# The output bias of a routed feed-forward block: added onto the residual by VectorE between tiles instead of by GpSimd in one piece

## The chip, the core and the metric

The kernel runs on one core of a Trainium2 chip. A core has five engines, each with its own instruction queue: TensorE (PE, matrix products; its weight loads are shown as PEld), VectorE (DVE), ScalarE (ACT), GpSimd (POOL) and SyncE (SP, which here only issues transfers). They work on the on-chip memory SBUF, TensorE writes its sums to PSUM, and they wait for each other by semaphores. The metric is the device time of one execution in microseconds (us), lower is better.

## The reference, cut to what matters

For each of 8 batches `b`, with 512 rows `x[b]` of 512 values and an expert `e = itok[b]`:

```python
h = gelu(x[b] @ Wi[e] + bi[e])             # 512 x 2048, exact gelu
o = h @ Wo[e] + bo[e]                      # 512 x 512
r = o + x[b]                               # the residual
y = (r - mean(r)) * rsqrt(var(r) + 1e-12)  # over the 512 values of a row
y = y * gamma[e] + beta[e]
out[b] = y with its neighbouring values turned by the angles theta[b], phi[b]
```

All values are float32. The change concerns `bo`: it is a vector of 512 values, the same for each row, and has to be added once to each of the 512 x 512 values of `r`.

## The kernel before, in words

TensorE multiplies numbers of a shortened float32 format, so each float32 operand is split into a high part (ScalarE rounds it) and a low part (VectorE subtracts the high part from the original), and each product is made of three matmuls: high by high, high by low, low by high (`three_products`, L245 to L250). The hidden dimension of 2048 is cut into 16 tiles of 128. A tile's weights (128 x 1024: its part of `Wi` and of `Wo`) lie in one of 4 slots. For tile t of a batch

- SP loads `w_raw` (L180), ScalarE rounds it to `w_high` (L348), VectorE makes `w_low` (L461, `low_w`);
- TensorE makes the tile's hidden values in 12 matmuls into `h_bank` (`sum_hidden`); it waits for `w_low` of that tile through the semaphore `w_split`;
- ScalarE applies gelu (L353) and rounds (`h_high`, L356), VectorE makes `h_low` (L466, `low_h`);
- TensorE adds the tile's share to the four row blocks of 128 rows in `row_bank`, 12 matmuls (`add_tile`). This is done two tiles late (`LAG = 2`), so TensorE's order is: hidden of tile t, shares of tile t-2, hidden of tile t+1, and so on.

TensorE's order within a batch is thus 32 groups of 12 matmuls, 384 in all. At the end of a batch come the shares of the last two tiles, and then the first two tiles of the next batch in a row. These need the next batch's `x` split as well: four `x_low` operations on VectorE (L455), behind the last `low_h` of the batch.

The finishing of a batch's rows is done during the next batch. VectorE first takes the four row blocks out of PSUM and adds the residual (`take_rows`, L473; it needs the residual with the bias on it), and then, between the tiles of the next batch, finishes one row block in each group of four tiles: moments behind the group's first tile, two scaled copies (L489) behind the second, rotation and result (L499, L506) behind the third, nothing behind the fourth. GpSimd makes the reciprocal standard deviation of each block (L621, L623), and issues the store (L630) when the block's result is there.

The order on VectorE and GpSimd is the order of the code. VectorE, for tile t: `low_h(t)`, `low_w(t + 2)`, one finishing step, and then the next tile. GpSimd, for a batch (`batch`, L661): finish row blocks 0 and 1 of the former batch, add the bias (`add_bias`, L632: four additions of 128 x 512, L637), finish row blocks 2 and 3, make the tables for this batch (`make_tables`: four products of L652 and two sums of L657, out of `param`, which holds gamma, beta and bo of the batch's expert, and of the angles). In the last batch the tables come directly behind the bias.

SP loads the residual (`x_residual`, L190) and `param` (L194) of a batch in its fifth tile or so. Batch 0 and batch 7 are written out; batches 1 to 6 are one loop on each engine.

Of the kernel before, what the change touches and what calls it, by code (L numbers as in the profile page):

```python
# [1 line left out]

# [9 lines left out]
ALU = mybir.AluOpType  # L30
# [9 lines left out]
def build(nc, xT, x_rows, experts, angles, weights, biases, params, out):  # L40

    BATCHES, _, KC, S = xT.shape
    E, TILES, _, TILE_W = weights.shape
    SB = x_rows.shape[2]
# [6 lines left out]
    with ExitStack() as ctx:  # L51
        def sb(name, shape, dt):
            return ctx.enter_context(nc.sbuf_tensor(name, shape, dt))

        def sem(name):
            return ctx.enter_context(nc.semaphore(name))
# [5 lines left out]
        x_residual = sb("x_residual", [P, SB, H], F32)  # L62
        param = sb("param", [P, 3, H], F32)
# [51 lines left out]
        residual_landed = sem("residual_landed")  # L115
        param_landed = sem("param_landed")
# [21 lines left out]
        residual_ready = sem("residual_ready")  # L138
# [26 lines left out]
        def is_first(n):  # L165

            return isinstance(n, int) and n == 0
# [279 lines left out]
        def _(dve):  # L447
# [3 lines left out]
            def low_x(b, chunks=range(KC)):  # L451
                for k in chunks:

                    dve.wait_ge(x_high_ready, KC * b + k + 1)
                    dve.tensor_tensor(x_low[:, k, :], x_raw[:, k, :], as_f32(x_high[:, k, :]),  # L455
                                      ALU.subtract).then_inc(x_split, 1)

            def low_w(b, t, slot):

                dve.wait_ge(w_high_ready, TILES * b + t + 1)  # L460
                dve.tensor_tensor(w_low[:, slot, :], w_raw[:, slot, :], as_f32(w_high[:, slot, :]),  # L461
                                  ALU.subtract).then_inc(w_split, 1)

            def low_h(b, t, slot):
                dve.wait_ge(h_high_ready, TILES * b + t + 1)
                dve.tensor_tensor(h_low[:, slot, :], hidden[:, slot, :], as_f32(h_high[:, slot, :]),  # L466
                                  ALU.subtract).then_inc(h_split, 1)

            def take_rows(b, s):

                dve.wait_ge(residual_ready, b + 1)
                dve.wait_ge(rows_summed, SB * b + s + 1)
                dve.tensor_tensor(rows[:, s, :], row_bank[:, s, :], x_residual[:, s, :],  # L473
                                  ALU.add).then_inc(rows_taken, 1)
# [36 lines left out]
            def reduce_angles():  # L511
# [19 lines left out]
                for i, part in enumerate((part1, part2, part3)):  # L531
# [8 lines left out]
                dve.tensor_scalar(to_cos[:], to_cos[:], -1.0, float(np.pi / 2), ALU.mult, ALU.add) \  # L540
                    .then_inc(angles_ready, 1)

            def batch(b, former, last=False):

                if former is not None:
                    for s in range(SB):
                        take_rows(former, s)
                for group in range(GROUPS):
                    for j in range(RING):
                        t = group * RING + j  # L550
                        if t < LAG:
                            low_w(b, t + LAG, (j + LAG) % RING)
                        low_h(b, t, j)
                        if LAG <= t < EARLY:
                            low_w(b, t + LAG, (j + LAG) % RING)
                        if former is not None and j in finish:
                            finish[j](former, group)
                        if is_first(b) and t == LAG:
                            reduce_angles()
                        if t == TILES - 2 and not last:  # L560
                            low_w(b + 1, 0, 0)
                if not last:
                    low_x(b + 1)
                    low_w(b + 1, 1, 1)
# [32 lines left out]
            b = BATCHES - 1  # L597
# [17 lines left out]
        @block.gpsimd  # L615
        def _(pool):
            def make_rstd(b, s):

                n = SB * b + s + 1
                pool.wait_ge(moments_ready, n)  # L620
                pool.tensor_tensor(var_eps[:, s:s + 1], moments[:, s, 1:2], epsilon[:], ALU.add).then_inc(eps_added, 1)  # L621
                pool.wait_ge(eps_added, n)
                pool.tensor_tensor(rstd[:, s:s + 1], var_eps[:, s:s + 1], minus_half[:], ALU.pow) \  # L623
                    .then_inc(rstd_ready, 1)

            def finish_rows(b, s):

                make_rstd(b, s)
                pool.wait_ge(normalized, SB * b + s + 1)
                pool.dma_start(out[b, s], result[:, s, :]).then_inc(stored, 16)  # L630

            def add_bias(b):  # L632

                pool.wait_ge(param_landed, 16 * (b + 1))
                pool.wait_ge(residual_landed, 16 * (b + 1))
                for s in range(SB):
                    op = pool.tensor_tensor(x_residual[:, s, :], x_residual[:, s, :], param[:, 2, :],  # L637
                                            ALU.add)
                op.then_inc(residual_ready, 1)

            def make_tables(b):

                def by_four(ap):
                    return ap.rearrange("p (j four) -> p j four", four=4)

                def turn(four):
                    return four[:, bass.ds(b, 1), :].to_broadcast([P, H // 4, 4])

                for to, which, four in ((beta_direct[:], 1, cos4), (beta_crossed[:], 1, sin4),
                                        (gain_direct[:, copy_of(b), :], 0, cos4),  # L650
                                        (gain_crossed[:, copy_of(b), :], 0, sin4)):
                    op = pool.tensor_tensor(by_four(to), by_four(param[:, which, :]), turn(four),  # L652
                                            ALU.mult)
                op.then_inc(beta_scaled, 1)
                pool.wait_ge(beta_scaled, b + 1)
                for i in range(2):
                    op = pool.tensor_tensor(pairs(shift[:, copy_of(b), :])[:, :, i], pairs(beta_direct[:])[:, :, i],  # L657
                                            pairs(beta_crossed[:])[:, :, 1 - i], ALU.add)
                op.then_inc(tables_ready, 1)

            def batch(b, former):  # L661
                if former is not None:
                    for s in range(SB // 2):
                        finish_rows(former, s)
                add_bias(b)
                if copy_of(b):
                    make_tables(b)
                if former is not None:
                    for s in range(SB // 2, SB):
                        finish_rows(former, s)  # L670
                if not copy_of(b):
                    make_tables(b)

                if former is None:
                    pool.sem_inc(result_free, 1)
                else:
                    pool.wait_ge(stored, 16 * SB * (former + 1))
                    pool.sem_inc(result_free, 1)

            pool.memset(epsilon[:], LN_EPS)  # L680
            pool.memset(minus_half[:], -0.5).then_inc(constant_ready, 1)

            pool.wait_ge(trig_ready, 1)
            by_angle = lambda ap: ap.rearrange("p b (a two) -> p (b a) two", two=2)
            for i in range(2):
                pool.tensor_copy(by_angle(cos4[:])[:, :, i], cosine[:])
                op = pool.tensor_scalar(by_angle(sin4[:])[:, :, i], sine[:], float(2 * i - 1), None, ALU.mult)
            op.then_inc(constant_ready, 1)
            pool.wait_ge(constant_ready, 2)
            batch(0, None)  # L690
            with pool.Fori(1, BATCHES - 1) as b:
                batch(b, b - 1)
            batch(BATCHES - 1, BATCHES - 2)

            def shift_shared(s):

                pool.wait_ge(rows_scaled, s + 1)
                pool.tensor_tensor(result[:, s, :], unshifted[:, s, :], shift[:, copy_of(BATCHES - 1), :],
                                   ALU.add).then_inc(rows_shifted, 1)

            for s in range(SB - 1):
                make_rstd(BATCHES - 1, s)
                pool.wait_ge(centred, s + 1)
                pool.tensor_tensor(minus_crossed[:, s, :], minus_centred[:, s, :],
                                   gain_crossed[:, copy_of(BATCHES - 1), :], ALU.mult).then_inc(crossed_ready, 1)
                if s > 0:
                    shift_shared(s - 1)
            make_rstd(BATCHES - 1, SB - 1)
            shift_shared(SB - 2)
# [32 lines left out]
```

## Time and profile before

| what | value |
| --- | --- |
| time, median of 3 runs | 724.72 us (724.67, 724.72 and 726.45) |
| profiled execution: span from first to last instruction | 724.4 us |
| the two shorter runs beside that span | 0.3 us more |
| TensorE busy | 705.5 us, 97% |
| VectorE busy | 439.5 us, 61% |
| ScalarE busy | 328.0 us, 45% |
| GpSimd busy | 165.0 us, 23% |
| TensorE granted clock, mean | 0.992 of full |

The busy times add up each engine's instructions. A matmul's record overlaps the next one's: its length is 0.39 us, but one starts every 0.23 us. The engine whose work is on the path that sets the end is found with the chain of waits, and a wait's cost in time is best read from when instructions start.

### The profile page before, as it was taken

What the parts mean: (1) busy time and instruction counts of PE and PEld (TensorE: products, weight loads), DVE (VectorE), ACT (ScalarE), POOL (GpSimd) and SP (SyncE); (2) the same over time, 40 slices, a digit from 0 to 9 for tenths busy, and PEclk for the clock granted to TensorE, in tenths of its full rate; (3) what the DMA queues carried; (4) which work ended last, traced back from release to release, by engine and by line L of the source; (5) the groups of instructions that cost most, each with busy time, mean ns of one, the idle gap of its engine ahead of it and who ended that gap; (6) DMA issues with size and microseconds to landing.
All of it is one profiled execution on the core that took longest, in us unless ns stands there. A gap on an engine that the chain in (4) does not pass through costs nothing.

```text
span 724.4 us, 9277 instructions
## 1 busy us (share of the span) xinstructions
PE 705.5 (97%) x3086; PEld 579.1 (80%) x3086; DVE 439.5 (61%) x550; ACT 328.0 (45%) x432; POOL 165.0 (23%) x188
## 2 busy tenths in 40 slices
PE   7999999999999999999999999999999999999993
PEld 4888888788887888878888788887888878888882
DVE  4443374746856478465775648656585665845658
ACT  5544454344444454434454444543454444544342
POOL 0160010302303042030410304112041310504506
PEclk9999999999999999999999999999999999999997
DMA  7534235253253433534244352544336353353201
GB/s 261 192 112 150 88 117 203 99 168 125 87 206 124 162 101 109 210 101 163 98 167 156 117 168 91 203 140 121 130 102 226 101 163 112 106 220 111 72 15 58
DMA packets 28752, 98.83 MB, mean 136 GB/s; under 512 B 3522, under 2 KB 3650, under 8 KB 27714
## 3 DMA queue, kind: packets, MB, share of 16 engines
q1 hardware_dynamic: 26210, 90.79, 37.5%
q0 software_dynamic: 2240, 7.34, 2.6%
q10 hardware_dynamic: 288, 0.52, 0.2%
q8 instruction: 7, 0.11, 0.1%
q14 instruction: 7, 0.06, 0.0%
HBM read 90.25 MB, written 8.39 MB: 136 GB/s over the span
## 4 chain that ended last, share of the span: by engine, by line
PE 91%; DVE 6%; ACT 1%; issue 1%; DMA 1%; SPq 0%; DVEq 0%
PE h_bank L248 16%; PE h_bank L249 15%; PE h_bank L250 15%; PE row_bank L249 15%; PE row_bank L250 15%; PE row_bank L248 15%; DVE w_low L461 4%; ACT w_high L348 1%; DMA w_raw<-weights_dram 1%; DVE stats L479 0%; DVE rows L473 0%; DVE turned_rows L590 0%; DMA expert<-experts_dram 0%; DVE result L506 0%; DVE w_low L568 0%
## 5 line engine op out<-in xcount | busy, mean ns | idle before, releaser
L461 DVE TENSOR_TENSOR w_low<-w_raw,w_high 128x1024 fp32r<-128x1024 f32 x126 | 177.4, 1408 | 152.2 <-ACT w_high L348 151.7
L248 PE MATMUL h_bank<-x_high,w_high 128*128 128x512 f32 x512 | 200.8, 392 | 5.6 <-DVE w_low L461 3.1
L348 ACT CAST w_high<-w_raw 128x1024 fp32r<-128x1024 f32 x126 | 132.6, 1052 | 160.4 <-PE row_bank L250 159.5
L249 PE MATMUL h_bank<-x_low,w_high 128*128 128x512 f32 x512 | 199.9, 390 | 0.0
L250 PE MATMUL h_bank<-x_high,w_low 128*128 128x512 f32 x512 | 199.7, 390 | 0.0
L248 PE MATMUL row_bank<-w_high,h_high 128*128 128x512 f32 x512 | 199.2, 389 | 0.0
L249 PE MATMUL row_bank<-w_low,h_high 128*128 128x512 f32 x512 | 199.2, 389 | 0.0
L250 PE MATMUL row_bank<-w_high,h_low 128*128 128x512 f32 x512 | 199.2, 389 | 0.0
L353 ACT ACTIVATE hidden<-h_bank,bias 128x512 f32<-128x512 f32 x128 | 88.2, 689 | 206.9 <-PE h_bank L250 206.8
L466 DVE TENSOR_TENSOR h_low<-hidden,h_high 128x512 fp32r<-128x512 f32 x128 | 90.5, 707 | 115.9 <-ACT h_high L356 114.9
L248 PEld LDWEIGHTS h_bank<-x_high,w_high 128*128 128x128 f32 x512 | 96.5, 188 | 28.7 <-DVE w_low L461 5.6
L250 PEld LDWEIGHTS h_bank<-x_high,w_low 128*128 128x128 f32 x512 | 96.5, 189 | 20.2
L249 PEld LDWEIGHTS h_bank<-x_low,w_high 128*128 128x128 f32 x512 | 96.6, 189 | 19.8
L248 PEld LDWEIGHTS row_bank<-w_high,h_high 128*128 128x128 f32 x512 | 96.1, 188 | 20.0
L250 PEld LDWEIGHTS row_bank<-w_high,h_low 128*128 128x128 f32 x512 | 96.1, 188 | 19.9
L249 PEld LDWEIGHTS row_bank<-w_low,h_high 128*128 128x128 f32 x512 | 96.1, 188 | 19.9
L356 ACT CAST h_high<-hidden 128x512 fp32r<-128x512 f32 x128 | 79.4, 621 | 4.1
L630 POOL DMA_DIRECT2D out_dram<-result x28 | 16.8, 598 | 264.9 <-DVE result L506 264.9
L621 POOL TENSOR_TENSOR var_eps<-moments,epsilon 128x1 f32<-128x1 f32 x32 | 13.5, 421 | 252.7 <-DVE moments L482 252.7
L637 POOL TENSOR_TENSOR x_residual<-x_residual,param 128x512 f32<-128x512 f32 x32 | 41.9, 1341 | 4.1 <-DMA param<-params_dram 4.0
L455 DVE TENSOR_TENSOR x_low<-x_raw,x_high 128x512 fp32r<-128x512 f32 x32 | 38.0, 1245 | 3.7 <-ACT x_high L343 3.7
L499 DVE TENSOR_TENSOR direct<-direct,crossed 128x256 f32<-128x256 f32 x58 | 22.8, 435 | 0.0
(47 smaller groups left out, 255.9 us busy)
## 6 DMA issues: line engine op xcount, KB each, us to landing
w_raw<-weights_dram SPq DMA_DIRECT2D x126, 512.0 KB, 3.4
x_residual<-x_rows_dram SPq DMA_DIRECT2D x8, 1024.0 KB, 5.9
x_raw<-xT_dram SPq DMA_DIRECT2D x30, 256.0 KB, 4.8
out_dram<-result POOLq DMA_DIRECT2D x28, 256.0 KB, 2.4
param<-params_dram SPq DMA_DIRECT2D x8, 768.0 KB, 7.9
w_raw<-weights_dram SPq DMA_DIRECT2D x4, 256.0 KB, 5.1
out_dram<-result SPq DMA_DIRECT2D x4, 256.0 KB, 2.0
x_raw<-xT_dram ACTq DMA_DIRECT2D x2, 256.0 KB, 3.6
```

What stands on the lines that cost most here:

```text
L248: pe.matmul(bank, s_high, m_high, start=first, stop=False)
L249: pe.matmul(bank, s_high, m_low, start=False, stop=False)
L250: return pe.matmul(bank, s_low, m_high, start=False, stop=last)
L348: act.copy(w_high[:, slot, :], w_raw[:, slot, :]).then_inc(w_high_ready, 1)
L353: act.activation(hidden[:, slot, :], h_bank[:, slot, :], ACT.Gelu, bias=bias[:, bass.ds(TILES * e + t, 1)]).then_inc(hidden_ready, 1)
L356: act.copy(h_high[:, slot, :], hidden[:, slot, :]).then_inc(h_high_ready, 1)
L455: dve.tensor_tensor(x_low[:, k, :], x_raw[:, k, :], as_f32(x_high[:, k, :]), ALU.subtract).then_inc(x_split, 1)
L461: dve.tensor_tensor(w_low[:, slot, :], w_raw[:, slot, :], as_f32(w_high[:, slot, :]), ALU.subtract).then_inc(w_split, 1)
L466: dve.tensor_tensor(h_low[:, slot, :], hidden[:, slot, :], as_f32(h_high[:, slot, :]), ALU.subtract).then_inc(h_split, 1)
L499: op = dve.tensor_tensor(pairs(direct[:])[:, :, i], pairs(direct[:])[:, :, i], pairs(crossed[:])[:, :, 1 - i], ALU.add)
L630: pool.dma_start(out[b, s], result[:, s, :]).then_inc(stored, 16)
L637: op = pool.tensor_tensor(x_residual[:, s, :], x_residual[:, s, :], param[:, 2, :], ALU.add)
```

## The change: who adds the bias, and when

VectorE adds the bias, one row block (128 x 512) at a time: behind tiles 9, 11, 13 and 15 of the batch, as the last thing of the tile. The semaphore `residual_ready` now counts row blocks, not batches. GpSimd's four additions are gone; its `make_tables` got a wait for `param`, which `add_bias` had done for it. Nothing else is changed (the file is 18 lines shorter, so line numbers in the rows of the changed kernel are lower: L529 is the addition, L437 `x_low`, L443 `w_low`, L448 `h_low`, L471 the scaled copies, L636 and L641 the tables, L612, L614 and L621 the finishing on GpSimd).

```diff
             def take_rows(b, s):
 
-                dve.wait_ge(residual_ready, b + 1)
+                dve.wait_ge(residual_ready, SB * b + s + 1)
                 dve.wait_ge(rows_summed, SB * b + s + 1)
...
+            def add_bias(b, s):
+
+                dve.wait_ge(param_landed, 16 * (b + 1))
+                dve.wait_ge(residual_landed, 16 * (b + 1))
+                dve.tensor_tensor(x_residual[:, s, :], x_residual[:, s, :], param[:, 2, :],
+                                  ALU.add).then_inc(residual_ready, 1)
...
                             reduce_angles()
+                        if t >= TILES // 2 and j % 2:
+                            add_bias(b, (t - TILES // 2) // 2)
                         if t == TILES - 2 and not last:
                             low_w(b + 1, 0, 0)
...
-            def add_bias(b):
-
-                pool.wait_ge(param_landed, 16 * (b + 1))
-                pool.wait_ge(residual_landed, 16 * (b + 1))
-                for s in range(SB):
-                    op = pool.tensor_tensor(x_residual[:, s, :], x_residual[:, s, :], param[:, 2, :],
-                                            ALU.add)
-                op.then_inc(residual_ready, 1)
...
             def make_tables(b):
...
+                pool.wait_ge(param_landed, 16 * (b + 1))
...
                         finish_rows(former, s)
-                add_bias(b)
                 if copy_of(b):
                     make_tables(b)
```

On GpSimd, in the loop over batches 1 to 6, this stood in a row before, from the store of row block 1 to the moments of row block 2:

```order
L630 DMA out_dram<-result 128x512
L634 ISA
L637 TENSOR_TENSOR x_residual<-x_residual,param 128x512 [waits residual_landed,param_landed]
L637 TENSOR_TENSOR x_residual<-x_residual,param 128x512 x3
L620 REGISTER_ALU
L621 TENSOR_TENSOR var_eps<-moments,epsilon 128x1 [waits moments_ready]
```

And now, the same place:

```order
L621 DMA out_dram<-result 128x512
L611 REGISTER_ALU
L612 TENSOR_TENSOR var_eps<-moments,epsilon 128x1 [waits moments_ready]
L614 TENSOR_TENSOR rstd<-var_eps,minus_half 128x1 [waits eps_added]
L621 ISA [waits normalized]
```

The four additions are gone from between the two, and no other operation has come in their place.

On VectorE, the end of the loop's body, from the scaled copies behind tile 13 to the last `w_low`, before (the first `w_low` here is tile 0 of the next batch, the second its tile 1):

```order
L489 SCALAR_TENSOR_TENSOR crossed<-rows,moments,gain_crossed 128x512
L466 TENSOR_TENSOR h_low<-hidden,h_high 128x512 [waits h_high_ready]
L499 TENSOR_TENSOR direct<-direct,crossed 128x256 [waits scaled]
...
L461 TENSOR_TENSOR w_low<-w_raw,w_high 128x1024 [waits w_high_ready]
L466 TENSOR_TENSOR h_low<-hidden,h_high 128x512 [waits h_high_ready]
L454 ISA
L455 TENSOR_TENSOR x_low<-x_raw,x_high 128x512 [waits x_high_ready]
...
L460 REGISTER_ALU
L461 TENSOR_TENSOR w_low<-w_raw,w_high 128x1024 [waits w_high_ready]
```

And now:

```order
L471 SCALAR_TENSOR_TENSOR crossed<-rows,moments,gain_crossed 128x512
L529 TENSOR_TENSOR x_residual<-x_residual,param 128x512 [waits residual_landed,param_landed]
L448 TENSOR_TENSOR h_low<-hidden,h_high 128x512 [waits h_high_ready]
L481 TENSOR_TENSOR direct<-direct,crossed 128x256 [waits scaled]
...
L443 TENSOR_TENSOR w_low<-w_raw,w_high 128x1024 [waits w_high_ready]
L448 TENSOR_TENSOR h_low<-hidden,h_high 128x512 [waits h_high_ready]
L529 TENSOR_TENSOR x_residual<-x_residual,param 128x512 [waits residual_landed,param_landed]
L436 ISA
L437 TENSOR_TENSOR x_low<-x_raw,x_high 128x512 [waits x_high_ready]
...
```

One addition stands ahead of `h_low` of tile 14, and one between `h_low` of tile 15 and the four `x_low`; the other two stand likewise behind the scaled copies of tile 9 and behind the `w_low` that is made in tile 11.

## Rows read from the trace of the kernel before

**Rows 1.** The page: the chain that ended last, share of the span by engine.
```profile
PE 91%; DVE 6%; ACT 1%; issue 1%; DMA 1%; SPq 0%; DVEq 0%
```

**Rows 2.** Waits of PE: engine, line, releaser: us in total, times, longest.
```profile
PE h_bank L248 <- DVE w_low L461: 3.1, 6, 0.5
```

**Rows 3.** Windows: batches 1 to 6, batch 7; busy us (instructions), clock, DMA share, GB/s.
```profile
98.07:625.25 527.18, 524.12 (x2305) 432.05 (x2304) 332.60 (x405) 238.04 (x312) 115.78 (x132) 1.00 0.41 140
625.25:712.07 86.82, 86.82 (x385) 71.86 (x383) 53.70 (x75) 37.77 (x49) 26.56 (x28) 1.00 0.29 100
```

**Rows 4.** Timeline, PE, tile 9 of batch 2: start us, us, engine, line, operation.
```profile
229.27 0.39 PE L250 MATMUL row_bank<-w_high,h_low 128*128 128x512 f32 x1
230.16 0.50 PE L248 MATMUL h_bank<-x_high,w_high 128*128 128x512 f32 x1 [0.50 <-DVE w_low L461]
230.50 0.39 PE L249 MATMUL h_bank<-x_low,w_high 128*128 128x512 f32 x1
```

**Rows 5.** Timeline, DVE, the same place.
```profile
225.35 4.76 DVE L461 TENSOR_TENSOR w_low<-w_raw,w_high 128x1024 fp32r<-128x1024 f32 x1 [1.64 <-ACT w_high L348]
```

**Rows 6.** Timeline, POOL, the same place: the four additions, merged into one row.
```profile
223.98 5.04 POOL L637 TENSOR_TENSOR x_residual<-x_residual,param 128x512 f32<-128x512 f32 x4
```

**Rows 7.** Timeline, DVE, from batch 2 to batch 3.
```profile
267.94 5.49 DVE L455 TENSOR_TENSOR x_low<-x_raw,x_high 128x512 fp32r<-128x512 f32 x4
273.36 1.21 DVE L461 TENSOR_TENSOR w_low<-w_raw,w_high 128x1024 fp32r<-128x1024 f32 x1
...
276.88 1.21 DVE L461 TENSOR_TENSOR w_low<-w_raw,w_high 128x1024 fp32r<-128x1024 f32 x1
```

**Rows 8.** Timeline, POOL, from batch 2 to batch 3: the tables.
```profile
267.42 1.51 POOL L652 TENSOR_TENSOR gain_direct<-param,cos 128x512 f32<-128x512 f32 x1
268.89 1.49 POOL L652 TENSOR_TENSOR gain_crossed<-param,sin 128x512 f32<-128x512 f32 x1
270.45 2.43 POOL L657 TENSOR_TENSOR shift<-beta_direct,beta_crossed 128x256 f32<-128x256 f32 x2
```

**Rows 9.** Line L455 (x_low) in 92:94.5, then 267.5:273: count, min/median/max ns, starts.
```profile
L455 DVE TENSOR_TENSOR x_low<-x_raw,x_high x4: 682/682/684, 92.2 to 94.0; 128x512 fp32r<-128x512 f32 x4
...
L455 DVE TENSOR_TENSOR x_low<-x_raw,x_high x4: 1332/1428/1530, 267.9 to 272.1; 128x512 fp32r<-128x512 f32 x4
```

**Rows 10.** Timeline, PE: first matmul of tile 2 in batch 3, of tile 15 in batch 7.
```profile
279.26 0.39 PE L248 MATMUL h_bank<-x_high,w_high 128*128 128x512 f32 x1
...
698.69 0.39 PE L248 MATMUL h_bank<-x_high,w_high 128*128 128x512 f32 x1
```

**Rows 11.** Timeline, DVE: behind tiles 9, 11 and 13 of batch 2.
```profile
238.83 0.74 DVE L489 SCALAR_TENSOR_TENSOR crossed<-rows,moments,gain_crossed 128x512 f32<-128x512 f32 x1
240.13 0.69 DVE L466 TENSOR_TENSOR h_low<-hidden,h_high 128x512 fp32r<-128x512 f32 x1 [0.55 <-ACT h_high L356]
...
251.03 0.69 DVE L466 TENSOR_TENSOR h_low<-hidden,h_high 128x512 fp32r<-128x512 f32 x1 [1.90 <-ACT h_high L356]
...
261.89 0.69 DVE L466 TENSOR_TENSOR h_low<-hidden,h_high 128x512 fp32r<-128x512 f32 x1 [0.55 <-ACT h_high L356]
```

**Rows 12.** Timeline, DVE, batch 7: `w_low` of tiles 9 and 15, and the end.
```profile
664.62 1.90 DVE L461 TENSOR_TENSOR w_low<-w_raw,w_high 128x1024 fp32r<-128x1024 f32 x1 [1.59 <-ACT w_high L348]
...
697.26 1.22 DVE L461 TENSOR_TENSOR w_low<-w_raw,w_high 128x1024 fp32r<-128x1024 f32 x1 [1.63 <-ACT w_high L348]
...
705.76 0.69 DVE L473 TENSOR_TENSOR rows<-row_bank,x_residual 128x512 f32<-128x512 f32 x1 [1.99 <-PE row_bank L250]
```

**Rows 13.** Timeline, batch 7: POOL's additions; PE's first matmul of tile 9.
```profile
662.84 6.08 POOL L637 TENSOR_TENSOR x_residual<-x_residual,param 128x512 f32<-128x512 f32 x4
...
668.77 0.39 PE L248 MATMUL h_bank<-x_high,w_high 128*128 128x512 f32 x1
```

**Rows 14.** Tile `param`: SP's issues (min/median/max ns, first and last start), time to landing.
```profile
L194 SPq DMA_DIRECT2D param<-params_dram x8: 332/333/333, 26.1 to 640.2; - x8
...
DMA to landing us min/median/max: 7.8/7.9/8.9
```

## The prediction

> **What bounds the kernel now.** I read the chain of waits first: TensorE holds 91% of it [rows 1], so a change elsewhere can only move the end where TensorE waits. The waits of TensorE come second. Outside the first 10 us there is one group: it waits six times for VectorE's `w_low`, 3.1 us in total, 0.5 us at most [rows 2]. Third, the windows by batch: batches 1 to 6 take 527.18 us for 6 x 384 matmuls, batch 7 takes 86.82 us from its first matmul to the start of its 384th, with the granted clock at 1.00, its upper level of 2.4 GHz, in both [rows 3]. So without a wait a matmul starts every 86.82 / 383 = 0.2267 us, a batch needs 384 x 0.2267 = 87.05 us, and six need 522.28 us. The six batches lose 527.18 - 522.28 = 4.90 us, or 0.82 us each.
>
> Fourth, the timeline at one of the six places. TensorE's last matmul ahead of tile 9 of batch 2 starts at 229.27, the next is shown at 230.16 and the one behind it at 230.50 [rows 4]. From 229.27 to 230.50 two steps of 0.2267 would take 0.45; 1.23 are taken, so 0.78 are lost here, more than the 0.50 that the wait shows. The list of waits therefore undersizes the loss: it counts 3.1 us, the starts give 4.90, and I go by the starts.
>
> What makes `w_low` late: it starts at 225.35 and takes 4.76 us [rows 5], where an undisturbed one takes 1.22 [rows 12]. It ends at 230.11. GpSimd's four bias additions run from 223.98 for 5.04 us [rows 6], 1.26 each, that is to 229.02. So VectorE's operation arrives 0.11 us into the second addition and comes to its end 1.09 us behind the fourth, nearly its whole own length: it stood still for three additions. In batch 7 the same four additions run from 662.84 [rows 13], `w_low` arrives at 664.62 and takes only 1.90 [rows 12], and tile 9 starts on time at 668.77. There the two engines took turns.
>
> The Trainium skill ("SBUF — State Buffer", section "Who interferes with whom") says that a VectorE instruction with two SBUF inputs and a GpSimd instruction that reads SBUF exclude each other, and that the one that started first holds the port to the end of its instruction. By that alone `w_low` would wait only for the rest of the second addition, be done by some 227.6, and TensorE would not wait at tile 9 at all: by the rule the change would give nothing back (724.7), by the row 4.9 us (719.8). The measured 4.76 us decide: here one VectorE operation stood behind three GpSimd operations in a row.
>
> **The change part by part.**
>
> *GpSimd's four additions go.* In the loop nothing takes their place, so from 223.98 until row block 2 GpSimd has nothing to run beside `w_low` of tile 9. That then ends at 225.35 + 1.22 = 226.57, about 2.9 us before TensorE can use it (229.27 + 0.23 = 229.50). Next late is nothing: the tiles around have their `w_low` as early. Gain: 6 x 0.82 = 4.90 us. The lower bound is what the waits show, 3.1 us. In batches 0 and 7 TensorE lost nothing at these additions, so nothing is to be had there.
>
> *VectorE's additions behind tiles 9, 11 and 13.* The nearest row for one 128x512 addition out of SBUF alone is `x_low` without GpSimd beside it: 0.68 us, one every (94.0 - 92.2) / 3 = 0.60 us [rows 9]. Behind tile 9 the second scaled copy starts at 238.83 and takes 0.74, and `h_low` starts at 240.13 after 0.55 us of idleness [rows 11]; the addition fills that gap and moves `h_low` by 0.05 us or so. Its cover is large: the shares of a tile are added two tiles later. Behind tile 13 the gap is the same 0.55, behind tile 11 it is 1.90. Cost nothing; if the cover went, 0.05 us a batch. The new waits cost nothing either: `param` is issued at the latest at 640.2 in batch 7, 15 us into the batch, and lands in 8.9 us at most [rows 14], while tile 9 comes after some 50 us; the residual is issued just ahead of it.
>
> *The addition behind tile 15.* This is the one place with a price. It goes ahead of the four `x_low`, and these run beside GpSimd's tables: they take 5.49 us in all [rows 7], 1.33 to 1.53 each instead of 0.68 [rows 9]. One thing that one sees in the rows: they end with GpSimd's work, one VectorE operation behind each GpSimd operation. `gain_direct`, `gain_crossed` and the two `shift` sums end at 268.93, 270.38 and, the last, 272.88 [rows 8], and the last `x_low` ends at 267.94 + 5.49 = 273.43. So the addition takes the first `x_low`'s turn, every `x_low` moves by one turn, and the last one falls behind the tables' end, where a turn costs 0.60. The queue behind it (the `x_low`, `w_low` of tile 1, four `take_rows`, `w_low` of tile 2) is then 0.60 us late. Its tightest user is tile 2: its `w_low` ends at 276.88 + 1.21 = 278.09 [rows 7], TensorE's first matmul of the tile starts at 279.26 [rows 10], a margin of 1.17. How much margin is needed shows in batch 7: `w_low` of tile 15 ends at 697.26 + 1.22 = 698.48 [rows 12], its matmul starts at 698.69 [rows 10], and with this 0.21 the batch ran at its full rate. So 1.17 - 0.21 = 0.96 us of delay are free, and 0.60 fit. From batch 0 to batch 1 no tables run, and the margin is larger. Bounds: below, nothing (no instruction goes away at this place, so there is no gain); above, a contended turn of up to 1.53, which is 0.57 over the free 0.96, 6 x 0.57 = 3.4 us. I take 0, by the row of the uncontended `x_low`, since the fifth operation runs after the tables.
>
> *Batches 0 and 7.* In batch 0 the tables start earlier by the four additions, with as much beside them as these had. In batch 7 the tables move ahead into the place of the additions, from 662.84, and meet `w_low` of tile 9 at 664.62. Taking turns as in the former rows, it takes some 1.9 us and is early. The addition behind tile 15 of batch 7 is covered by the wait of `take_rows` for TensorE, 1.99 us ahead of 705.76 [rows 12]. Cost nothing; the upper bound is a rival below.
>
> Sum: 724.4 (the profiled span) - 4.90 + 0 = 719.5 us of span. The median of the runs, 724.72, stands 0.3 us above that span, and I add the same: **719.8 us**.
>
> **The rivals.**
>
> *The boundary takes part of it back.* The delay ahead of tile 2 is a contended turn (between 1.43, the median, and 1.53) and not 0.60. Then 0.57 us are lost in each of six batches, 3.4 us: 719.8 + 3.4 = 723.2. For it: an operation is added exactly where all four neighbours are contended. Against: GpSimd's work there is not longer than before, and once it is over nothing contends.
>
> *Slower: VectorE stands behind all the tables.* At tile 9 one operation stood still for three of GpSimd's. If the addition behind tile 15 does the same until the tables end at 272.88, it ends where the last `x_low` did, 273.43, and the four `x_low` follow at 0.60: the queue is 4 x 0.60 = 2.4 us late, 1.44 over the free 0.96, and six times that is 8.6 us: 719.8 + 8.6 = 728.4. It turns slower from a delay of 0.96 + 0.82 = 1.78 us. Against it: all four `x_low` under the tables got a turn, the longest after 1.53 - 0.68 = 0.85 us of waiting; the addition arrives at the same moment as the first of them.
>
> *The tables hold `w_low` of tile 9 in batch 7.* If they hold it to their end, with GpSimd operations of 1.0 to 1.5 us, six of them last until some 670 us and `w_low` ends 1.1 later, at 671: TensorE, due at 668.77, loses 2.5 us once: 722.3.
>
> *The stall stays,* because it isn't GpSimd's additions that hold `w_low`: 724.7. Against: the ends of both fit to 1.09 us, and no `w_low` away from GpSimd's work is long.
>
> **How the numbers follow.** A measurement of this kernel can tell about 0.3%, 2.2 us, from no change: faster means below 722.5. My forecast of 719.8 (its own range 719.2 to 721.6, the upper end if only the 3.1 us of the waits come back) has 0.80; the part taken back at the boundary 0.06 (within 0.3%); slower by the tables 0.05; the tables of batch 7 0.05 (faster, just); the stall that stays 0.04. So faster 0.85, within 0.3% 0.10, slower 0.05. The range goes from 719.0 to 722.3, to the case of batch 7, and leaves out 0.15.
>
> **What would show it.** Right: TensorE's waits for `w_low` behind the start are gone, the batches take 87.05 us each, the longest `w_low` is below 2.5 us, VectorE's additions take about 0.7 us behind tiles 9, 11 and 13 and about 1.5 behind tile 15. The step at the boundary is wrong if `w_low` of tile 2 ends later than 0.21 us before its matmul. The first step is wrong if a `w_low` of 4 us remains. The whole is wrong if TensorE waits for something that no row of before has.

## The result, and the profile after

| | median | runs | ratio to the kernel before, 95% interval |
| --- | --- | --- | --- |
| kernel before | 724.86 us | 4 (724.67 to 726.45) | |
| changed kernel | 721.92 us | 4 (721.59 to 722.49) | 0.9954 (0.9941 to 0.9967) |
| changed kernel, second time | 721.08 us | 6 (719.82 to 722.71) | 0.9942 (0.9929 to 0.9956) |

The change makes the kernel faster by 0.3 to 0.7%. The predicted 719.8 us is 2.1 us below the first median; the measured time lies in the predicted range, near its upper end. The profiled execution of the changed kernel has a span of 719.8 us, where the sum had 719.5. So the sum of the spans was met to 0.3 us, and most of the difference lies outside it.

The page of the changed kernel, share of its chain by engine; TensorE had 91% before [rows 1], VectorE 6% and ScalarE 1%:

```profile
PE 96%; DVE 2%; DMA 1%; issue 1%; SPq 0%; ACT 0%; DVEq 0%
```

The windows of the changed kernel, batches 1 to 6 and then batch 7 to the start of its last matmul (columns as in [rows 3]: us, then busy us and instructions of PE, PEld, DVE, ACT, POOL, then clock, DMA share and GB/s):

```profile
98.39:620.64 522.25, 522.25 (x2306) 432.44 (x2305) 324.50 (x429) 238.19 (x312) 84.98 (x108) 1.00 0.41 142
620.64:707.49 86.85, 86.85 (x385) 71.85 (x383) 54.30 (x80) 37.77 (x49) 18.07 (x24) 1.00 0.29 100
```

The six batches took 527.18 us [rows 3] and take 522.25: 4.93 us less. TensorE's busy time in the first window equals the window: it does not wait once in six batches. VectorE has 24 operations more there and is busy 8.1 us less (324.50 for 332.60), because its operations no longer stand still beside GpSimd's additions.

Lines of the changed kernel, `w_low` and the additions (count: min/median/max ns, first and last start):

```profile
L443 DVE TENSOR_TENSOR w_low<-w_raw,w_high x126: 1194/1225/1397, 14.4 to 692.6; 128x1024 fp32r<-128x1024 f32 x126
...
L529 DVE TENSOR_TENSOR x_residual<-x_residual,param x32: 682/684/1532, 62.7 to 699.1; 128x512 f32<-128x512 f32 x32
```

No `w_low` takes more than 1.40 us, where the one at tile 9 took 4.76 [rows 5]. The additions take 0.68 us, and 1.53 in the places beside the tables.

VectorE of the changed kernel behind tile 9, and from batch 2 to batch 3 (start us, us, engine, line; answers to [rows 11] and [rows 7]):

```profile
237.48 0.75 DVE L471 SCALAR_TENSOR_TENSOR crossed<-rows,moments,gain_crossed 128x512 f32<-128x512 f32 x1
238.14 0.68 DVE L529 TENSOR_TENSOR x_residual<-x_residual,param 128x512 f32<-128x512 f32 x1
238.78 0.69 DVE L448 TENSOR_TENSOR h_low<-hidden,h_high 128x512 fp32r<-128x512 f32 x1
...
266.59 1.53 DVE L529 TENSOR_TENSOR x_residual<-x_residual,param 128x512 f32<-128x512 f32 x1
268.04 4.65 DVE L437 TENSOR_TENSOR x_low<-x_raw,x_high 128x512 fp32r<-128x512 f32 x4
272.62 1.21 DVE L443 TENSOR_TENSOR w_low<-w_raw,w_high 128x1024 fp32r<-128x1024 f32 x1
...
276.15 1.21 DVE L443 TENSOR_TENSOR w_low<-w_raw,w_high 128x1024 fp32r<-128x1024 f32 x1
```

GpSimd and TensorE of the changed kernel at the same boundary (answers to [rows 8] and [rows 10]):

```profile
266.06 1.51 POOL L636 TENSOR_TENSOR gain_direct<-param,cos 128x512 f32<-128x512 f32 x1
267.54 1.49 POOL L636 TENSOR_TENSOR gain_crossed<-param,sin 128x512 f32<-128x512 f32 x1
269.10 2.44 POOL L641 TENSOR_TENSOR shift<-beta_direct,beta_crossed 128x256 f32<-128x256 f32 x2
...
277.91 0.39 PE L230 MATMUL h_bank<-x_high,w_high 128*128 128x512 f32 x1
```

Behind tile 9 the addition fills the gap as laid out. At the boundary the addition stands still for the rest of `gain_direct` (1.53 us), takes the turn that the first `x_low` had, and the last `x_low` falls behind the end of the tables (269.10 + 2.44 = 271.54). `w_low` of tile 2 ends at 276.15 + 1.21 = 277.36, its first matmul starts at 277.91: a margin of 0.55 us, where 1.17 - 0.60 = 0.57 was predicted.

### The profile page after: what moved, and what is told of

Same layout as the page of the kernel before. It is cut to its first block, busy times and chain, and to the rows that moved or that the text cites. A ratio compares the mean times of both kernels' runs of the same rounds, so it can differ in the third digit from the quotient of the medians.

```text
span 719.8 us, 9326 instructions
## 1 busy us (share of the span) xinstructions
PE 704.2 (98%) x3086; PEld 579.6 (81%) x3086; DVE 432.4 (60%) x582; ACT 328.1 (46%) x432; POOL 119.6 (17%) x156
## 4 chain that ended last, share of the span: by engine, by line
PE 96%; DVE 2%; DMA 1%; issue 1%; SPq 0%; ACT 0%; DVEq 0%
PE h_bank L230 16%; PE h_bank L232 16%; PE h_bank L231 16%; PE row_bank L232 16%; PE row_bank L230 16%; PE row_bank L231 16%; DMA w_raw<-weights_dram 1%; DVE stats L461 0%; DVE rows L455 0%; DVE turned_rows L581 0%; DMA expert<-experts_dram 0%; DVE result L488 0%; DVE w_low L559 0%; DVE crossed L471 0%; SPq L159 0%
## 5 line engine op out<-in xcount | busy, mean ns | idle before, releaser
L443 DVE TENSOR_TENSOR w_low<-w_raw,w_high 128x1024 fp32r<-128x1024 f32 x126 | 154.4, 1226 | 163.3 <-ACT w_high L330 163.3
L448 DVE TENSOR_TENSOR h_low<-hidden,h_high 128x512 fp32r<-128x512 f32 x128 | 88.6, 692 | 108.2 <-ACT h_high L338 107.9
L612 POOL TENSOR_TENSOR var_eps<-moments,epsilon 128x1 f32<-128x1 f32 x32 | 13.0, 407 | 294.6 <-DVE moments L464 294.6
L621 POOL DMA_DIRECT2D out_dram<-result x28 | 16.7, 595 | 264.1 <-DVE result L488 264.1
L437 DVE TENSOR_TENSOR x_low<-x_raw,x_high 128x512 fp32r<-128x512 f32 x32 | 32.9, 1086 | 3.6 <-ACT x_high L325 3.6
L529 DVE TENSOR_TENSOR x_residual<-x_residual,param 128x512 f32<-128x512 f32 x32 | 27.0, 842 | 0.0
```

What stands on the lines that cost most here:

```text
L529: dve.tensor_tensor(x_residual[:, s, :], x_residual[:, s, :], param[:, 2, :], ALU.add).then_inc(residual_ready, 1)
```

## The experiments

There were twelve experiments, two of them the two kernels unchanged. The first four ask where the 2.1 us went, and test the two terms of the sum each by itself.

**The two kernels again.** Nothing is edited; each run's span is read beside its time.

> The kernel before, unchanged, once more, to see each run's span beside its time. Theory A (the profiled execution of before was a long one): what lies around the span is the same for both kernels, about 1.8 us as in the four runs of the changed kernel, so runs of 724.7 us have spans of about 722.9 us, and only a run of about 726.2 us has the recorded span of 724.4. Theory B (the changed program carries more time outside its span than the one before): runs of 724.7 us have spans of 724.4 us. In both, the profile shows the six stalls of TensorE at tile 9; under A a typical run loses less at them than the 4.9 us of the recorded execution, about 3.1 us in all.

> The changed kernel, unchanged, once more, on the same chip as the kernel before. Theories A and B both expect 721.6 to 722.5 us with spans 1.8 us shorter, and no stall of TensorE at tile 9. If the offset of 1.8 us is a matter of the chip or of the session and not of the program, it changes here and is the same for both kernels.

Measured: 725.01 us for the kernel before (11 runs, 724.52 to 726.21), and 725.35 for 23 runs of it beside the four kernels of this group; 721.08 for the changed one. In these 34 runs of the kernel before and in all ten of the changed one the time is 1.66 to 1.83 us more than the span. Theory B falls, and the first half of A holds: by these offsets a span of 724.4 belongs to a run of some 726.2 us, one of the longer ones (the time of the profiled execution itself is not on record), and taking it for a run of 724.7 was a mistake. The second half of A falls too. Window of the kernel before, second profile, batches 1 to 6:

```profile
97.21:624.38 527.17, 524.11 (x2305) 432.04 (x2304) 332.62 (x405) 238.14 (x312) 115.89 (x132) 1.00 0.40 140
```

The loss in the six batches is the same to 0.01 us in a run of span 723.9 and in one of 724.4. These two differ ahead of batch 1, which starts at 97.22 us in the first and at 98.07 in the second, and a little behind the last matmul, which starts 12.62 and 12.37 us before the end of the span.

**Without the additions.** The kernel before, with nothing in the place of the four additions:

```diff
-                dve.wait_ge(residual_ready, b + 1)
+                dve.wait_ge(residual_landed, 16 * (b + 1))
...
-                add_bias(b)
```

The function `add_bias` goes too, and `make_tables` waits for `param` as in the changed kernel.

> The kernel before with GpSimd's four bias additions left out and nothing in their place (the output lacks bo). If the stall at tile 9 comes from these additions and VectorE's additions are free, as predicted, this has the time of the changed kernel within 0.3 us (about 721.9 us), batches 1 to 6 of 87.05 us each and no stall. Rival (VectorE's additions give a part of the gain back, out of sight): it is faster than the changed kernel by 1 us or more.

Measured: 720.97 us (4 runs, 719.77 to 721.85), against 721.08 for the changed kernel in the same group. Its batches 1 to 6:

```profile
98.42:620.66 522.24, 522.24 (x2306) 432.58 (x2304) 311.88 (x405) 238.03 (x312) 85.42 (x108) 1.00 0.41 141
```

522.24 us here, 522.25 in the changed kernel: the additions on VectorE cost at most 0.01 us, the additions on GpSimd 4.9. That the stall goes with the four additions is shown, and the rival that VectorE gives part of it back falls.

**Two more turns at the boundary.** The changed kernel, with the suspected cost trebled:

```diff
                             add_bias(b, (t - TILES // 2) // 2)
+                            if t == TILES - 1:
+                                for n in range(2):
+                                    dve.tensor_tensor(spare[:, n, :], x_residual[:, 0, :], param[:, 2, :],
+                                                      ALU.add)
```

> The changed kernel with two more additions of the same size (into a tile that nothing reads) behind the fourth one, ahead of the four x_low. Prediction's step: each one more operation costs one uncontended turn, 0.60 us, since the tables end in the meantime; the queue is 3 x 0.60 = 1.80 us later than in the kernel before, 0.84 us over the free 0.96 us, so tile 2 of each batch 1 to 7 starts late: 6 x 0.84 = 5.0 us at the batches 2 to 7 whose first tiles lie beside tables, and next to nothing at batch 1: about 727 us. Rival (an added turn is a contended one of 1.4 to 1.5 us): 3 x 1.45 = 4.35 us later, 3.4 us lost at each of six, some 20 us: about 742 us. Rival (the margin at tile 2 isn't what decides): no change, 722 us.

Measured: 726.52 us (10 runs, 725.39 to 727.86), 5.4 us above the changed kernel in the same group. VectorE and TensorE at the boundary from batch 2 to batch 3:

```profile
267.63 1.53 DVE L530 TENSOR_TENSOR x_residual<-x_residual,param 128x512 f32<-128x512 f32 x1
269.09 2.78 DVE L554 TENSOR_TENSOR spare<-x_residual,param 128x512 f32<-128x512 f32 x2
271.79 3.15 DVE L438 TENSOR_TENSOR x_low<-x_raw,x_high 128x512 fp32r<-128x512 f32 x4
...
278.39 1.21 DVE L444 TENSOR_TENSOR w_low<-w_raw,w_high 128x1024 fp32r<-128x1024 f32 x1
...
278.77 0.39 PE L233 MATMUL h_bank<-x_high,w_low 128*128 128x512 f32 x1
279.66 0.50 PE L231 MATMUL h_bank<-x_high,w_high 128*128 128x512 f32 x1 [0.50 <-DVE w_low L444]
```

Its batches 2 to 6:

```profile
185.64:625.00 439.36, 436.88 (x1921) 359.62 (x1920) 278.55 (x371) 198.43 (x260) 70.50 (x90) 1.00 0.40 140
```

The additions took the contended turns, and the four `x_low` together only 3.15 us instead of 5.49. Batches 2 to 6 take 87.87 us each, 0.83 more than 87.04; batch 1 takes 87.04, and batch 7 loses 0.83 as well, 5.0 us in all. The predicted loss was 0.84 each. From the start of the first operation at the boundary to the start of tile 2's `w_low` it is 276.88 - 267.94 = 8.94 us in the kernel before [rows 7], 9.56 in the changed one and 10.76 here: 0.62 for one more operation and 1.82 for three. So the price of a turn (0.60) is shown, and so, within 0.03 us, are the free 0.96: one addition fits, three don't. How the 0.96 divides into the margin of 1.17 and the 0.21 that is needed is not shown by this run.

**Later additions.** Why did `w_low` stand behind three additions in the loop and take turns in batch 7? The kernel before, with 1, 2 or 4 small GpSimd operations ahead of the additions, so that `w_low` arrives at another moment:

```diff
                 pool.wait_ge(residual_landed, 16 * (b + 1))
+                for n in range(4):
+                    pool.tensor_tensor(spare[:, n:n + 1], epsilon[:], epsilon[:], ALU.add)
                 for s in range(SB):
```

> The kernel before, with one small GpSimd operation (128x1, about 0.2 to 0.3 us) ahead of the four additions, so that they start later beside VectorE's w_low of tile 9. Theory C (the moment of arrival decides): w_low lost three turns because it arrived 0.1 us into an addition, at the hand-over from one to the next; arriving 1.1 us into the first addition it gets its turn behind that one, takes at most 2.5 us, and the six stalls of TensorE are gone. Theory D (in the loop VectorE always stands behind the whole row of additions): w_low ends about 1.1 us behind the fourth addition as before, which is now 0.25 us later, and each stall grows by 0.25 us to some 1.07 us of lost time.

> The same with two small operations ahead (about 0.4 to 0.5 us). Theory C: w_low arrives about 0.9 us into the first addition and takes its turn behind it, no stall. Theory D: w_low ends behind the fourth addition, each of the six stalls costs about 1.3 us, the time is 3 us longer than before.

> The same with four small operations ahead (about 0.9 us). Theory C: w_low arrives about 0.4 us into the first addition, as far in as in batch 7 of the kernel before, and takes its turn behind it, no stall. Theory D: each of the six stalls costs about 1.7 us, the time is 5 us longer than before.

Measured: 725.83, 726.61 and 730.21 us (one run each). The small operations shift the additions by 0.15 us each, less than the 0.25 that I had expected. With one of them, GpSimd and VectorE at tile 9 of batch 2:

```profile
223.05 5.04 POOL L640 TENSOR_TENSOR x_residual<-x_residual,param 128x512 f32<-128x512 f32 x4
...
224.27 4.91 DVE L462 TENSOR_TENSOR w_low<-w_raw,w_high 128x1024 fp32r<-128x1024 f32 x1 [1.64 <-ACT w_high L349]
```

With four of them, the same place of batch 2, and tile 9 of batch 7:

```profile
225.72 5.04 POOL L640 TENSOR_TENSOR x_residual<-x_residual,param 128x512 f32<-128x512 f32 x4
...
226.51 5.34 DVE L462 TENSOR_TENSOR w_low<-w_raw,w_high 128x1024 fp32r<-128x1024 f32 x1 [1.64 <-ACT w_high L349]
...
667.51 6.48 POOL L640 TENSOR_TENSOR x_residual<-x_residual,param 128x512 f32<-128x512 f32 x4
...
668.66 1.23 DVE L462 TENSOR_TENSOR w_low<-w_raw,w_high 128x1024 fp32r<-128x1024 f32 x1 [1.59 <-ACT w_high L349]
```

Theory C falls. Arriving 1.22 or 0.79 us into the first addition, `w_low` still ends 1.09 us behind the fourth (224.27 + 4.91 = 229.18 against 223.05 + 5.04 = 228.09), in all six batches of each kernel. In batch 7 of the last one it arrives 1.15 us into the first addition and runs undisturbed. In the loop it stood still at arrivals on both sides of that moment (1.22 with one small operation, 1.08 with two). So, by this one pass, the moment alone does not decide between the loop and batch 7. Theory D holds: the loss of a typical batch grows from 0.82 to 0.95, 1.11 and 1.39 us, by the shift each time. The sizes that D gave were too large by the smaller shift, and for four operations the time of 730.21 holds a further wait of 1.1 us for an `h_low` at the end of batch 1 that neither theory had.

**Whose loop.** Either engine's loop over batches 1 to 6 written out, in the kernel before (`dve` likewise):

```diff
-            with pool.Fori(1, BATCHES - 1) as b:
+            for b in range(1, BATCHES - 1):
                 batch(b, b - 1)
```

> The kernel before with GpSimd's loop over batches 1 to 6 written out, so that its four additions stand in straight code with waits on constants in every batch, as in batch 7. VectorE keeps its loop. Theory F (GpSimd's loop code makes its additions keep VectorE out): w_low of tile 9 takes turns in all batches, at most 2.5 us, batches 1 to 6 take 87.05 us, about 4.9 us less in all. Theory G (VectorE's loop code makes w_low lose its turn) and theory H (neither loop; in batch 7 something else differs, such as the tables right behind the additions): w_low stays at 4.8 us and the six batches at 87.85 us.

> The kernel before with VectorE's loop over batches 1 to 6 written out, so that w_low waits on a constant in every batch; GpSimd keeps its loop. Theory G: w_low of tile 9 takes turns, at most 2.5 us, the batches take 87.05 us. Theories F and H: w_low stays at 4.8 us, the batches at 87.85 us.

Measured: 722.12 us with GpSimd's loop written out, 725.39 with VectorE's (one run each, beside 725.21 of the kernel before). VectorE's written out, the line of `w_low`:

```profile
L461 DVE TENSOR_TENSOR w_low<-w_raw,w_high x126: 1190/1225/4791, 13.9 to 696.5; 128x1024 fp32r<-128x1024 f32 x126
```

Theory G falls. GpSimd's written out, tile 9 of batch 1 and of batch 2:

```profile
136.05 5.04 POOL L637 TENSOR_TENSOR x_residual<-x_residual,param 128x512 f32<-128x512 f32 x4
...
137.75 4.42 DVE L461 TENSOR_TENSOR w_low<-w_raw,w_high 128x1024 fp32r<-128x1024 f32 x1 [1.64 <-ACT w_high L348]
...
223.54 6.04 POOL L637 TENSOR_TENSOR x_residual<-x_residual,param 128x512 f32<-128x512 f32 x4
...
225.25 1.93 DVE L461 TENSOR_TENSOR w_low<-w_raw,w_high 128x1024 fp32r<-128x1024 f32 x1 [1.64 <-ACT w_high L348]
```

Theory F holds for batches 2 to 6: `w_low` takes 1.93 us in each, the additions stretch to 6.04 instead, and the batches take 87.04 each. It misses batch 1, which takes 87.50: there `w_low` arrives at the same moment to 0.01 us (1.70 and 1.71 behind the first addition's start) and stands behind the rest of the row as in the loop. Writing the loop out also changed the moment: in the kernel before `w_low` arrives 1.37 us behind that start in the loop, and 1.78 in batch 7, where it got its turn. So in batches 2 to 6 the form of the code and the moment changed together, and which of them freed `w_low` is not shown. Neither alone tells the outcomes apart: in straight code it stood still at 1.70, and ran undisturbed at 1.15. That the form of GpSimd's code has a part in it is likely; why batch 1 differs was not settled.

**More warm-ups.** The first 15 us are left as the main source of the spread. The changed kernel's window from 8 to 12 us:

```profile
8.00:12.00 4.00, 2.38 (x7) 1.94 (x8) 3.12 (x6) 3.37 (x6) 0.00 (x0) 0.79 1.01 361
```

The same window of its second profile:

```profile
8.00:12.00 4.00, 3.89 (x15) 2.43 (x15) 2.84 (x5) 2.53 (x5) 0.00 (x0) 1.00 0.94 357
```

And with 26 warm-up matmuls instead of 14:

```profile
8.00:12.00 4.00, 4.00 (x19) 2.95 (x18) 3.20 (x6) 3.10 (x5) 0.00 (x0) 1.00 0.96 351
```

In the first, TensorE had paused 2.4 us for the first weights, and the granted clock of the window is 0.79: a part of it at the lower level of 1.2 GHz, where matmuls start every 0.43 us. In the second the first weights' low part was there 2.4 us earlier (6.50 + 0.69 us instead of 8.88 + 0.69), the pause was 0.2 us, and the clock stayed at 2.4 GHz. The third fills the pause.

```diff
-WARM_UPS = 14
+WARM_UPS = 26
```

> The changed kernel with 26 instead of 14 warm-up matmuls ahead of the first weights. Theory E (the spread of the runs, and what is left between the forecast and the median, comes from the first 15 us: when the first weights land, and whether the granted clock falls to half in the pause of TensorE ahead of them): with the pause filled the clock stays at its upper level, tile 2 of batch 0 starts as soon as its w_low is there, and the median is 0.5 to 1.0 us below that of the changed kernel, 720.3 to 721.0 us, with fewer runs above 722. Rival (the spread comes from elsewhere): no difference, 721.5 us with the same spread.

> The kernel before with 26 instead of 14 warm-up matmuls, to take the change's worth with the noise of the start out of it. If batches 1 to 6 lose 4.9 us in every run, as in all profiles, the median is 4.9 us above that of the changed kernel with 26 warm-ups: about 725.1 us against 720.2 us. Rival (a typical run loses less than the profiled ones, 3 to 4 us): about 723.7 us.

> The changed kernel with 26 warm-up matmuls again, to stand beside the kernel before with 26 on the same chip: 720.2 us as before, with a spread below 1 us. If the start's noise isn't what the warm-ups took away, the spread is back at 2 to 3 us.

Measured: the changed kernel with 26 warm-ups 720.17 us (6 runs, 719.72 to 720.24; just below what E gave), ratio to the kernel before 0.9915 (0.9898 to 0.9932), and the second time 720.40 (6 runs, 719.82 to 720.98), ratio 0.9927 (0.9912 to 0.9942); the kernel before with 26 warm-ups 725.06 (12 runs, 724.83 to 725.71). The runs of the kernel before spread over 3.0 us with 14 warm-ups (17 runs on the same chip) and over 0.9 with 26. Those of the changed kernel spread over 2.9 us with 14 (ten runs; the first four alone over 0.9) and over 0.5 and 1.2 with 26. The mean granted clock is 0.993 to 0.995 in all 24 runs with 26 warm-ups, and goes down to 0.989 without: theory E holds for the spread. Between the two with 26 warm-ups on one chip lie 725.06 - 720.40 = 4.66 us, close to the 4.9 of the batches and not 3 to 4. This is also the fastest version found. Whether the warm-ups lower the median of the kernel before as well can't be told: its ratio is 0.9993 (0.9985 to 1.0002).

## Why the prediction was right, and where it was off

- **What bounds the kernel: right.** TensorE at its full rate but for tile 9. Reading the loss from the starts of matmuls (4.90) and not from the list of waits (3.1) was right: 4.93 us came back.
- **The additions on GpSimd: right in cause and size.** Leaving them out gives 522.24 us for the six batches, as moving them does.
- **The additions behind tiles 9, 11 and 13: right,** nothing to be seen.
- **The addition behind tile 15: right** to 0.02 us in the margin left, and the run with three turns shows the point from which it costs.
- **Batch 7: right in outcome, too high in size.** `w_low` of tile 9 takes 1.40 us there (1.9 was expected), and TensorE doesn't wait.
- **The step that failed: from the span to the median.** The prediction set the profiled span of 724.4 beside the median of 724.72 and took 0.3 us for the rest. It is 1.7 to 1.8 us in each of 44 runs, and the profiled execution was, by that, one of the longer ones. With 1.8 the sum gives 719.5 + 1.8 = 721.3 us; the first matmul of the changed kernel's profile starts 0.3 us later (9.62 us instead of 9.32), which makes it 721.6, and that is what the profiled execution took (721.63). The median lies 0.3 us above it, within the spread of the runs.
- **A term put at nothing: how the runs start.** The wrong rest is not the whole of the miss, since 724.72 - 4.90 is 719.8 as well, whatever lies around the span. Medians differed by only 2.9 us in the first comparison and 4.3 in the second. The prediction took the runs of both kernels to be alike outside the six batches, and they weren't: the mean granted clock was 0.989 to 0.991 in five of the ten runs of the changed kernel, and 0.990 or 0.991 in six of 62 runs of the kernel before (three groups of runs). At a clock of 0.994 the spans are 722.7 to 724.2 us before (20 runs, mean 723.3) and 718.0 and 718.5 after, 5.1 us apart, close to the 4.9 of the batches. In the profiles of both kernels with 14 warm-ups the clock of batches 1 to 6 is 1.00, so the lower means come from outside them.
- **The range: luck in part.** 721.92 lies above the forecast's own range (719.2 to 721.6). The whole range holds it only since it goes up to 722.3 for the rival of batch 7, which did not come; nothing in it stood for the step that failed.
- **A small slip:** the prediction has `w_low` done by some 227.6 us if it waited for the rest of the second addition alone; by its own rows it is 225.35 + 1.15 + 1.22 = 227.7. Nothing else hangs on it.
- **The rivals.** None came. The slower one, VectorE behind all the tables, was not seen at any boundary: with three operations more there, the turns still alternated.

Left open: why the lower clock came in half of the changed kernel's runs with 14 warm-ups and in few of the kernel before. It may be chance, in four and six runs, or the changed program; these runs have no trace each.

## What to carry to other kernels

Compare a profiled span with the time of that same execution, not with the median of others, and see how far runs of one kernel differ at the start before promising a fraction of a per cent. Read a stall's price from the starts of the instructions on the bound engine, and hold each added operation against the margin of the next user in the queue: here 0.60 of 0.96 us free cost nothing, 1.80 cost 0.83 each time. Work that two engines contend for is best put where its cover is measured; the same additions cost 4.9 us in one piece on GpSimd and nothing spread over VectorE's gaps.

## What the runs showed of the hardware

VectorE and GpSimd don't always take turns. One VectorE subtraction of 128x1024 stood still for the rest of one GpSimd addition and two or three more, 4.76 to 5.37 us instead of 1.22, in all 42 passes of the loop (six in each of seven profiles with the additions in GpSimd's loop: the kernel before twice, and five edits of it). In batch 7 of the same profiles, where both engines run straight code, it took 1.23 to 2.19 us. The Trainium skill ("SBUF — State Buffer", "Who interferes with whom") says that the one that issues second is blocked until the first has finished. Here it was blocked for the instructions behind the first as well, and which engine issued first didn't tell the two outcomes apart: at an arrival 1.70 us behind the start of the first addition both came about.

The granted clock fell to its lower level behind a pause of TensorE of 2.4 us (between 8 and 12 us of the changed kernel's profile, mean 0.79); with a pause of 0.2 us, or one filled with warm-up matmuls, it stayed at the upper level (1.00 in the same window).
